# A decoder in one kernel: the clip of the first gated layer's gate moved behind Silu

**Trace summary.** One profiled execution on the slowest core, in us unless ns is written; L12 is line 12 of the kernel. 1 busy time (PEld: TensorE's weight loads), 2 busy tenths in 40 slices (PEclk: granted clock), 3 DMA queues, 4 the chain that ended last, 5 costly groups with the idle time before them and its releaser, 6 DMA issues.

```text
span 4171.4 us, 77110 instructions
## 1 busy us (share of the span) xinstructions
PE 3472.2 (83%) x27060; PEld 2580.5 (62%) x27060; DVE 2871.5 (69%) x8713; ACT 1567.4 (38%) x3422; POOL 836.3 (20%) x2836
## 2 busy tenths in 40 slices
PE   3666678888788789999999999976799998897667
PEld 1333467767444678888666666654688886454346
DVE  4776478888678456666888888856444445886566
ACT  1555554554355224444211111124433333453443
POOL 2111256676111220000001000011100000111123
PEclk8998579999899679999999999988899999998889
DMA  3111000000221000000010000011000001211110
GB/s 115 45 43 26 1 1 12 1 1 11 79 52 44 1 1 9 1 1 1 1 43 1 1 1 1 8 31 44 15 1 1 1 1 32 51 48 38 44 39 20
DMA packets 163957, 90.56 MB, mean 22 GB/s; under 512 B 48662, under 2 KB 160278, under 8 KB 162934
## 3 DMA queue, kind: packets, MB, share of 16 engines
q1 hardware_dynamic: 162570, 70.97, 6.9%
q10 hardware_dynamic: 1008, 14.65, 0.9%
HBM read 27.97 MB, written 2.30 MB: 7 GB/s over the span
## 4 chain that ended last, share of the span: by engine, by line
PE 49%; DVE 26%; issue 7%; POOL 6%; ACT 6%; SPq 4%; DMA 2%; DVEq 0%; ACTq 0%; POOLq 0%
PE banks L967 10%; PE banks L948 8%; PE banks L950 8%; SPq L1918 3%; DVE negm L1439 3%; PE banks L1064 3%; ACT work L1094 2%; PE banks L849 2%; POOL work L1841 2%; DVE negm L1436 2%; ACT work L1131 2%; PE banks L1052 2%; PE banks L825 1%; DVE k_stack L1788 1%; PE banks L662 1%
## 5 line engine op out<-in xcount | busy, mean ns | idle before, releaser
L967 PEld LDWEIGHTS banks<-weights,work 128*128 128x128 f32 (+1 forms) x4096 | 599.0, 196 | 109.8 <-DVE work L1664 36.8
L967 PE MATMUL banks<-weights,work 128*128 128x128 f32 (+1 forms) x4096 | 630.9, 284 | 28.3 <-ACT work L1200 21.9
L948 PE MATMUL banks<-xnT,weights 128*128 128x256 f32 x1984 | 616.0, 395 | 24.8 <-ACT work L1200 21.1
L1826 POOL TENSOR_SCALAR rstd<-var 128x2 int32<-128x2 int32 (+1 forms) x192 | 38.0, 198 | 2967.3 <-DVE var L1336 2965.2
L1131 ACT ACTIVATE work<-banks 128x384 f32<-128x384 f32 (+1 forms) x896 | 426.1, 536 | 371.0 <-PE banks L754 120.6
L950 PE MATMUL banks<-xnT,weights 128*128 128x256 f32 x1856 | 563.6, 386 | 0.0
L1094 ACT ACTIVATE work<-banks 128x512 f32<-128x512 f32 (+3 forms) x432 | 219.5, 515 | 634.7 <-PE banks L1019 412.7
L950 PEld LDWEIGHTS banks<-xnT,weights 128*128 128x128 f32 x1856 | 360.7, 194 | 51.3
L948 PEld LDWEIGHTS banks<-xnT,weights 128*128 128x128 f32 x1984 | 321.1, 196 | 49.1 <-ACT work L1200 24.2
L1685 DVE SCALAR_TENSOR_TENSOR x<-banks,gates,x 128x128 f32<-128x128 f32 x960 | 287.9, 344 | 57.9 <-PE banks L967 46.3
L1841 POOL TENSOR_SCALAR work<-work 128x256 f32<-128x256 f32 x256 | 293.0, 1144 | 141.7 <-ACT work L1198 128.4
(11 more groups left out here) (256 smaller groups left out, 6510.0 us busy)
## 6 DMA issues: line engine op xcount, KB each, us to landing
q_stack<-work SPq DMA_DIRECT2D x480, 64.0 KB, 2.0
k_stack<-work SPq DMA_DIRECT2D x288, 64.0 KB, 2.0
q_stack<-in_rows_q SPq DMA_DIRECT2D x100, 64.0 KB, 2.2
weights<-in_packed ACTq DMA_DIRECT2D x1, 4226.0 KB, 13.7
weights<-in_packed ACTq DMA_DIRECT2D x1, 3932.0 KB, 14.2
weights<-in_packed ACTq DMA_DIRECT2D x1, 3168.5 KB, 13.5
k_stack<-work SPq DMA_DIRECT2D x192, 16.0 KB, 1.8
q_stack<-negmT SPq DMA_DIRECT2D x160, 12.0 KB
```

The source lines that it names most:

```text
L948: mm = pe.matmul(ps[:, 0:SEQ], w(f"{f}_w1")[:, c * P:(c + 1) * P], xnT[:, lane, :], start=True, stop=True)
L967: mm = pe.matmul(banks_t[:, acc, t * P:(t + 1) * P], hid[p0:p1, lane, chunk % 3, t * P:(t + 1) * P], w(f"{f}_w2")[p0:p1, chunk * P:(chunk ...
```

**Timings so far.**

| what | before |
|---|---|
| time, median of 3 runs | 4171.1 us (4167.09 to 4178.86) |
| time of the profiled execution | 4173.23 us |
| span of the profile | 4171.4 us |
| PE busy | 3472.2 us (83%) |
| DVE busy | 2871.5 us (69%) |
| ACT busy | 1567.4 us (38%) |
| POOL busy | 836.3 us (20%) |
| the gate's clip on DVE, 256 times | 555.4 to 1049.6 us of the span |
| mean granted TensorE clock | 0.918 |

**Computes.**

```python
def _L0_ffn_ref(x, norm_scale, wg, bg, w1, b1, w2, b2):
    ...
    xn = xf * jax.lax.rsqrt(jnp.mean(xf * xf, axis=-1, keepdims=True) + EPS) * norm_scale
    logits = xn @ wg + bg
    vals, idx = jax.lax.top_k(logits, K)
    gates = jax.nn.softmax(vals, axis=-1)
    ...
    h = jnp.einsum('th,ehd->etd', xn, w1) + b1[:, None, :]
    a = jnp.minimum(h[..., ::2], LIMIT)              # LIMIT = 7.0
    b = jnp.clip(h[..., 1::2], -LIMIT, LIMIT)
    s = a * jax.nn.sigmoid(ALPHA * a) * (b + 1.0)    # ALPHA = 1.702
    y = jnp.einsum('eti,eih->eth', s, w2) + b2[:, None, :]
    t = jnp.einsum('eth,te->th', y, gate_full)
    return x + t.reshape(shape)
```

**Change tried.** The gate's clip leaves VectorE. ScalarE's Silu reads the gate half from PSUM, with its scale 1.702 and a bias, `f0_b1s`, made once as 1.702 times the layer's bias. The clip comes afterwards: the product of gate and other half takes the smaller of Silu's value and the constant Silu(1.702 * 7), in the same VectorE instruction. The tile `ab` and the signal `a_ready` go. The planned lengths of the steps of stage `f0` are others, so the merged list of steps is another one; the sum of a unit's steps goes from 27.49 to 32.10.

```diff
+SILU_MAX = float(SWISH * 7.0 / (1.0 + np.exp(-SWISH * 7.0)))
...
+        ("chunk", "f0"): 0.83, ("stats", "f0"): 6.03, ("norm", "f0"): 2.21, ("turn_norm", "f0"): 0.44,
+        ("logits", "f0"): 6.82,
...
-        ("stats", "f0"): 3.83, ("norm", "f0"): 2.61, ("turn_norm", "f0"): 1.81, ("logits", "f0"): 4.04,
-        ("chunk", "f0"): 0.76,
...
+        f0_b1s = sb("f0_b1s", [P, CH0])
...
-        ab = both(1280, 2, SEQ)
...
-        a_ready = signal("a_ready", ch("f0"))
...
                     if f == "f0":
-                        act.wait_ge(a_ready.s, a_ready.at(f, b, c))
                         act.activation(ub[:, lane, c % 2, :], ps[:, SEQ:2 * SEQ], ACT.Identity,
                                        bias=f0_b3p[:, c:c + 1]).then_inc(u_in.s, 1)
-                        act.activation(sg[:, lane, c % 2, :], ab[:, lane, c % 2, :], ACT.Silu,
-                                       scale=SWISH).then_inc(sg_ready.s, 1)
+                        act.activation(sg[:, lane, c % 2, :], ps[:, 0:SEQ], ACT.Silu, scale=SWISH,
+                                       bias=f0_b1s[:, c:c + 1]).then_inc(sg_ready.s, 1)
...
+                    dve.tensor_scalar(f0_b1s[:, :], w("f0_b1"), SWISH, None, ALU.mult)
                     link(dve.tensor_scalar(f0_b3p[:, :], w("f0_b3"), 1.0, None, ALU.add))
...
-            def first_half(f, b, c):
-                lane = stream_of(f, b)
-                ps = see(banks, "hid", f, b, c)
-                if c >= 2:
-                    after(sg_ready, f, b, c - 2)
-                dve.tensor_scalar(ab[:, lane, c % 2, :], ps[:, 0:SEQ], w("f0_b1")[:, c:c + 1], 7.0, ALU.add,
-                                  ALU.min).then_inc(a_ready.s, 1)
-
...
-                dve.tensor_tensor(hid[:, lane, c % 3, :], ub[:, lane, c % 2, :], sg[:, lane, c % 2, :],
-                                  ALU.mult).then_inc(hid_ready.s, 1)
+                dve.scalar_tensor_tensor(out=hid[:, lane, c % 3, :], in0=sg[:, lane, c % 2, :], scalar=SILU_MAX,
+                                         in1=ub[:, lane, c % 2, :], op0=ALU.min, op1=ALU.mult).then_inc(hid_ready.s, 1)
...
-                if f == "f0" and c < CHUNKS[f]:
-                    first_half(f, b, c)
```

More of the change, by code:

```diff
@@ L185 @@
 ENDS = {(f, e): step for f in EXPERTS for _, e, _, _, _, last, step in PIECES[f] if last}
[L189 to L194, removed]
+SPAN = {
+        "stats": 5.5, "norm": 1.3, "turn_norm": 1.2, "project": 2.2, "split": 9, "begin": 0, "max": 1.3,
+        "split_max": 1.5, "turn_max": 4, "core": 1.3, "back": 2.6, "turn": 1.4, "out": 2, "cross_project": 2.5,
+        "cross_khat": 2.5, "cross_scores": 2.8, "cross_turn": 2.5, "cross_out": 3, "logits": 1.2, "chunk": 1.5,
+        "select": 2, "o_project": 2.5, "o_scores": 2.9, "o_turn": 0.9, "o_max": 1.6, "o_norm": 1.8, "o_back": 0.9,
+        "o_values": 1.4, "o_out": 3,
[2 rows of a table added]
         ("stats", "a0"): 2.2, ("norm", "a0"): 0.16, ("turn_norm", "a0"): 1.2, ("project", "a0"): 2.92,
```

**Outcome.** Faster: a run takes 1.3% less time than it did.

The changed kernel takes 4117.91 us (median of 4 runs, 4110.4 to 4118.46) against 4169.1 us before (4 runs on the same chip): a ratio of 0.987, with a 95% interval of 0.9849 to 0.9891. The profiled execution has a span of 4115.8 us, 55.6 us less than the 4171.4 us of before.

A forecast was written before the change was run, and what follows sets the result against it. TensorE, at 1.57 us a chunk, was taken to bound, with GpSimd named next. Allowing for waits, 1.68 us a chunk instead of 1.91 gives 256 times 0.23, or 59 us less: 4112 us, 4080 to 4150 in 8 of 10 cases.

The forecast's parts named there:

- the freed VectorE: First gated layer: the clip leaves VectorE, 0.48 us a chunk, so its work falls from 1.63 to 1.15 us a chunk.
- the hop that falls out: First gated layer: without the way over VectorE, Identity and Silu start at once, GpSimd is fed and the bank freed earlier.
- 1.68 us a chunk: First gated layer: expected pace after the change, against 1.91 us before, with some of the gain kept by fixed-order waits.
- 59 us of layer: First gated layer: 256 chunks times 0.23 us gained; the layer's end moves by it and all later stages follow.
- TensorE with 1.57 us a chunk: First gated layer: the bound after the change, from 82.11 us busy in 100; at that pace the gain would be 87 us.
- GpSimd, at 1.143 us and some roots: First gated layer: named after TensorE as bound, with 1.143 us for its clip and some roots.
- a margin for waits: First gated layer: waits in fixed program order keep some gain, so 1.68 us a chunk instead of 1.57.
- Silu from PSUM: ScalarE in the gated layer: Silu with a bias takes 0.473 us instead of 0.407, a small addition on an engine half idle.
- The strongest way to end slower: Both layer ends: routing and norm ahead of other lanes' chunks lengthen TensorE's waits, giving 4190 us; chance of slower 0.04.

**Why the prediction was right.**

**The main cause.** The kernel became faster because the gate's clip no longer stands on VectorE between TensorE and ScalarE. With the move alone, step lengths as before, it took 4102.4 us instead of 4169.4, and with the new step lengths alone 4170.3. The layer got 59.3 us shorter, and nearly all of the 55.6 us of the span lie in it. ScalarE's wait for the clip, 123.2 us in 250, is gone, and TensorE's waits for the bank that Silu frees fell from 24.7 us to 0.7.

**Hop or load.** The forecast counted on both the freed VectorE and the hop that falls out (TensorE's result no longer reaches ScalarE by way of VectorE), and both were at work. With a clip-sized instruction put back on VectorE that no other engine waits for, the kernel took 4143.5 us, 25.6 of the 51.2 us lost again. With a one-column instruction at the clip's old place, for which ScalarE waits, it took 4157.0 us, 39.1 us lost. The two overlap, since an in-order VectorE that is fuller also releases ScalarE later. Which weighs more is not settled: the one-column run has a load of its own (an estimated 11 us) and a lower granted clock, and its two executions with the changed kernel's mean clock lost only 24 and 30 us.

**The size.** Forecast were 1.68 us a chunk and 59 us of layer; measured were 1.71 us and 59.3 us. That the second fits so closely is partly luck: 0.20 us a chunk makes 51 us over 256 chunks, and about 8 us more came outside the 250 us in which the chunk is read, which the forecast did not price. The total came to 51.2 us, where the forecast had 59 below 4171. What it left out are the new step lengths, which on the moved clip cost 15.5 us in all (4102.4 us without, 4117.9 with them).

**What bounds afterwards.** Here the forecast named TensorE with 1.57 us a chunk first and GpSimd, at 1.143 us and some roots, second. The runs turn that round. With half of GpSimd's clip left out the kernel fell to 0.970 of the one before (4048.6 against 4176.3 us on that chip), where the change alone has 0.987; the chunk fell to 1.44 us, and only then was TensorE full (97.35 us in 100). So TensorE's 1.57 us, read at a clock of 0.95, was no floor: at 1.00 it was busy about 1.50 us a chunk in the run that only moved ScalarE's copy of the gates forward (87.66% of 1.71), and about 1.40 us where it hardly waited (97.35% of 1.44). GpSimd's price was too low: its clip went from 1143 to 1210 ns, since of 256 clips 152 instead of 80 took about 1.3 us rather than 1.06, and with the roots of the norm it is busy 82 us in 100. That the chunk came out near the forecast rests on taking a margin for waits above the wrong floor.

**Silu from PSUM** took 0.469 us against 0.407 and cost nothing, as said: ScalarE has 37 us idle in 100.

**Slower through the new order.** The strongest way to end slower was put so: the new step lengths bring a lane's norm and routing in front of other lanes' chunks, TensorE's waits grow at both ends of the layer, and the time is 4190 us. The new order does lose time, 15.5 us where 4190 lay 78 above the forecast's 4112, but not in that way. The loss is in the steady stretch, where 250 us held 147 clips with the new order and 156 with the old, and TensorE's waits there do not make it: with the changed kernel's longest wait, 1.65 us once a sequence for ScalarE's copy of the gates, cut to 0.6 by moving the copy forward (one of 1.44 us for VectorE came instead), and the clock at 1.00, the layer took 434.8 us instead of 434.9 and the ratio to the kernel before stayed 0.987. What goes with the loss is GpSimd: at nearly the same busy share (81.94 and 81.96 us of 700 to 800) its clips took 1210 ns with the new order and 1180 with the old, as 152 and 116 of the 256 took about 1.3 us. That is 2.5%, less than half of the 6% between 147 and 156 clips. On the kernel before the new order lengthened the clip as well, 1143 to 1185 ns, and cost nothing, as GpSimd did not pace there. No run changed the clip's duration under both orders, so the cause of the 15.5 us stays open.

**What to carry to other kernels.**

On engines that work in program order, an instruction between two others can cost by its hop as well as by its time: look for the releaser of the idle time behind it (here 123 of 250 us), and give the consumer the producer's output directly, moving a clip behind the function that follows where the mathematics allows it, as Silu stays under its value at the bound for every smaller input and above it for every larger one. Before pricing the gain, ask of each engine what it would do at the new pace, with its duration at the highest overlap in the rows and not its mean: the next bound was GpSimd, the engine with a modest share. Step lengths fitted to one version of the instructions need to be checked again with the move alone, since a fit can give back a part of the gain.

**What the runs showed of the hardware.**

GpSimd's clip of 128x256 mostly took 1.30 us when a VectorE product was already under way at its start, and 1.06 us otherwise. Counted by start times in the trace of the changed kernel, 149 of the 155 clips of the first kind took over 1.26 us, and 3 of the other 101. A product that began in the first 0.1 us of a clip was itself the longer one, 0.66 us at the median instead of 0.42 (19 clips); one that began later left both at 1.06 and 0.42 us (33 clips). Each product starts as the clip ahead of it ends, so clips that stand end to end meet one at their start. The Trainium skill, GPSIMD Engine Reference, section 8 (Key points), says that GpSimd shares its SBUF interfaces with VectorE and that there is contention with VectorE instructions with two SBUF inputs, which the product is; the rows agree with that for products near the start of a clip, but no run took the product away, so it is not shown as the cause.

TensorE's granted clock fell to 0.50, which is its lower level of 1.2 GHz, behind eight of the 14 waits of about 1.65 us that came once in each sequence; with ScalarE's copy moved forward the longest wait of the steady stretch was 1.44 us, the clock stayed at 1.00, and the time did not change. The Trainium skill, TensorE: Matmul & The Clock Gate, section "HAM oscillation — how this bites in real kernels", tells of a kernel that falls back in clock at each of its regular waits and pays for it; here the clock fell behind a part of the waits only, and the price was nil as long as GpSimd set the pace.
